# A one-core GNN layer kernel: 12 whole steps in a new order, single-step loads, and a rebuilt last stage

### What is the reference?

```python
xn = layernorm(x)
# GAT layer 1: 8 heads, h = xn @ W1[head]; e = leaky_relu(a_s.h[src] + a_d.h[dst]); softmax over dst; sum of alpha*h[src]
h1 = elu(gat(xn, W1, a_src1, a_dst1, b1, concat=True))           # 128 x 6144
gnn = gat(h1, W2, a_src2, a_dst2, b2)                            # 6144 -> 768, one head
# linear attention: 12 heads of 64, features relu(proj_mat . t)/16 + 0.001 of q and k
mix = performer(xn @ qkv_w.T + qkv_b) @ proj_w.T + proj_b
x = x + gnn + mix
out = x + gelu(layernorm(x) @ w_in.T + b_in) @ w_out             # hidden width 48
```

### Which lines change?

What it does, part by part:

- Loads are of one step each, into twelve buffers. The edge lists go onto SyncE's queue between the first loads, and the small arrays, the vectors of the heads and the arrays of the last stage get new places.
- q, k and v follow head 0 and not head 2. Whole steps are 0 to 4, 38, 42, 48, 54, 57, 61 and 65: 12 in place of 22; 108 are split. Stages and pairs have new distances.
- GpSimd makes no one-hots. VectorE makes all in eight two-source operations of 1024 bf16 elements, two columns side by side, and takes over clearing and constants. The counts stand behind step 4.
- The normalised rows are turned in three pieces, and the first step can start behind the first piece's copy.
- Single small operations go: the diagonal of the source scores, the negation of the maximum, the added epsilon, the Relu ahead of elu's exponential.
- Behind step 100 TensorE sums the columns of w_in, and VectorE makes centred weights (twice, for two row halves).
- In the last stage the un-normalised residual rows are turned and multiplied with the centred weights; the result is multiplied by 1/sigma, which TensorE spreads over a row. The residual rows are put into PSUM by an identity matmul (keep_rows), and the second product is two matmuls of 64 rows (HALF_ROWS), one for each half of the columns, onto them. ScalarE and VectorE copy a half each and each half has its store, on two queues. The 11 fillers are gone.

```diff
-STEPS_PER_LOAD = 3
-QKV_AFTER = 3
+STEPS_PER_LOAD = 1
+QKV_AFTER = 1
 GROUPS = ([("head", h, TB) for h in range(QKV_AFTER)] + [("q", 0, TB), ("k", 1, TB), ("v", 2, TB)]
           + [("head", h, TB) for h in range(QKV_AFTER, HEADS)] + [("layer2", 0, HEADS * TB), ("out", 0, TB)])
 STEPS = [(g, j) for g, (_, _, n) in enumerate(GROUPS) for j in range(n)]
...
-RAW = 4
+RAW = 12
...
-WHOLE = (0, 1, 2, 3, 4, 7, 8, 9, 10, 12, 13, 15, 18, 22, 24, 28, 30, 36, 48, 58, 64, 65)
+WHOLE = (0, 1, 2, 3, 4, 38, 42, 48, 54, 57, 61, 65)
...
-WARM_START, WARM_END = 13, 11
+WARM_START, WARM_END = 13, 0
...
-HEAD_AT = dict(zip(STAGES, (1, 2, 6, 6, 6, 7, 7, 8, 10, 9, 11, 12, 13, 14, 16, 19)))
-BESIDE_AT = dict(zip(STAGES, (1, 2, 5, 4, 5, 6, 6, 7, 9, 8, 10, 10, 13, 14, 16, 19)))
-TAIL_AT = dict(zip(STAGES, (0, 1, 2, 2, 3, 3, 6, 5, 6, 6)))
+HEAD_AT = dict(zip(STAGES, (1, 14, 17, 17, 17, 18, 17, 19, 21, 20, 22, 22, 24, 25, 28, 30)))
+BESIDE_AT = dict(zip(STAGES, (1, 2, 7, 7, 8, 9, 9, 10, 12, 11, 13, 14, 16, 16, 19, 21)))
+TAIL_AT = dict(zip(STAGES, (0, 1, 2, 2, 2, 3, 6, 5, 5, 5)))
...
-PAIR_STARTS = (41, 53, 65, 71, 78, 92)
...
-HOT_BEFORE_LO, HOT_BEFORE_SPLITS, HOT_REST_AT = 10, 19, 2
-COUNT_AT, COUNTED_AT = 10, 11
...
+PAIR_STARTS = (30, 35, 45, 51, 57, 63)
...
+FFN_LOADS_AT, CENTRE_AT = 86, 100
+HALF_ROWS = P // 2
+HOT_RUN, HOT_PAIR, SINGLE_LOADS = 8, 2, 0
+HOT_BEFORE_LO, HOT_BEHIND_LO = 2, 6
+PIECES = ((0, 1), (1, 3), (3, TB))
+COUNT_AT, COUNTED_AT, SCALED_AT = 4, 11, 17
+ROWS_AFTER, SMALLS_AFTER, VECS_AFTER, FIRST_VECS_AFTER = 7, 19, 14, 18
+ROW_SPLIT_AT, LOW_ROWS_AT = 4, 7
...
-            nc.gpsimd.iota(column[:, :], [[1, P]], base=0, channel_multiplier=0,
-                           allow_small_or_imprecise_dtypes=True).then_inc(const_ready, 1)
             nc.gpsimd.memset(minus_half[:, :], -0.5).then_inc(const_ready, 1)
...
+            nc.gpsimd.memset(minus_one[:, :], -1.0).then_inc(const_ready, 1)
             nc.gpsimd.memset(ones[:, :], 1.0).then_inc(const_ready, 1)
-            nc.gpsimd.memset(row_sb[:, :], 0.0).then_inc(rows_clear, 1)
...
-            pool.wait_ge(edges_landed, 32)
-            nc.gpsimd.tensor_copy(endf[:, :, :], ends[:, :, :]).then_inc(endf_ready, 1)
-            pool.wait_ge(endf_ready, 1)
-            for c in range(SRC_BEFORE_RSTD):
-                nc.gpsimd.tensor_scalar(hot[:, 0, c, :], column[:, :], endf[:, 0, c:c + 1], None, ALU.is_equal)
-            pool.wait_ge(var_ready, 1)
-            nc.gpsimd.tensor_tensor(rstd[:, :], vpe[:, :], minus_half[:, :], ALU.pow).then_inc(rstd_ready, 1)
-            for c in range(SRC_BEFORE_RSTD, SRC_BY_POOL):
-                last = nc.gpsimd.tensor_scalar(hot[:, 0, c, :], column[:, :], endf[:, 0, c:c + 1], None, ALU.is_equal)
-            last.then_inc(hot_src_ready, 1)
-            pool.wait_ge(var_ready, 2)
-            nc.gpsimd.tensor_tensor(rstd[:, :], vpe[:, :], minus_half[:, :], ALU.pow).then_inc(rstd_ready, 1)
+            nc.gpsimd.iota(column[:, :, :], [[1, P], [0, HOT_PAIR]], base=0, channel_multiplier=0,
+                           allow_small_or_imprecise_dtypes=True).then_inc(column_ready, 1)
+            for n in range(2):
+                pool.wait_ge(var_ready, n + 1)
+                nc.gpsimd.tensor_tensor(rstd[:, :], vpe[:, :], minus_half[:, :], ALU.pow).then_inc(rstd_ready, 1)
+                if n == 0:
+                    pool.wait_ge(qkT_psum, 2)
+                    nc.gpsimd.memset(w_cent[:, :, :], 0.0).then_inc(clear_parts, 1)
...
-            for a in range(2):
-                act.wait_ge(xT_psum, a + 1)
-                nc.scalar.copy(xT[:, 3 * a:3 * a + 3, :].rearrange("p t n -> p (t n)"), wk[:, a, 0:HALF]).then_inc(xT_f_ready, 1)
-            nc.scalar.copy(halves(xT_hi[:, :, :].rearrange("p t n -> p (t n)")), blocks(wk)).then_inc(xT_hi_ready, 1)
+            for k, (t0, t1) in enumerate(PIECES):
+                act.wait_ge(xT_psum, k + 1)
+                piece = small[:, 0:P] if k == 0 else wk[:, k - 1, 0:(t1 - t0) * P]
+                nc.scalar.copy(xT[:, t0:t1, :].rearrange("p t n -> p (t n)"), piece).then_inc(xT_f_ready, 1)
+            act.wait_ge(xT_f_ready, len(PIECES))
+            nc.scalar.copy(xT_hi[:, :, :], xT[:, :, :]).then_inc(xT_hi_ready, 1)
...
-            nc.scalar.activation(expo[:, 0:1], ident[:, 0:1], ACT.Gelu)
+            nc.scalar.activation(mrec[:, 0:1], ident[:, 0:1], ACT.Gelu)
             for a in range(2):
-                act.wait_ge(ynT_psum, a + 1)
-                nc.scalar.copy(et[:, a * HALF:(a + 1) * HALF], wk[:, a, 0:HALF]).then_inc(ynT_ready, 1)
+                act.wait_ge(x2T_psum, a + 1)
+                nc.scalar.copy(et[:, a * HALF:(a + 1) * HALF], wk[:, a, 0:HALF]).then_inc(x2T_ready, 1)
             act.wait_ge(ffn1_psum, 1)
-            act.wait_ge(ffn_landed, 16 * 3)
-            nc.scalar.activation(f_hid[:, :], small[0:HID, 0:P], ACT.Gelu, bias=b_in_sb[:, 0:1], scale=1.0).then_inc(gelu_ready, 1)
+            nc.scalar.copy(f_sum[:, :], small[:, 0:P]).then_inc(f_sum_ready, 1)
+            act.wait_ge(f_pre_ready, 1)
+            nc.scalar.activation(f_hid[:, :], f_pre[:, :], ACT.Gelu, bias=b_in_sb[:, 0:1], scale=1.0).then_inc(gelu_ready, 1)
+            act.wait_ge(ffn2_psum, 1)
+            nc.scalar.copy(yt[:, 0:HALF], acc[1 - G_OUT % 2][:, 0, 0:HALF]).then_inc(low_half_ready, 1)
+            act.wait_ge(low_half_ready, 1)
+            act.dma_start(out[:, 0:HALF], yt[:, 0:HALF]).then_inc(stored, 16)
 
 
...
+            def hot_run(n):
+
+                a, r = n // (EC // HOT_RUN), n % (EC // HOT_RUN)
+                pairs = HOT_RUN // HOT_PAIR
+                like = [P, pairs, P, HOT_PAIR]
+                ends_of_run = endf[:, a, r * HOT_RUN:(r + 1) * HOT_RUN].rearrange("p (u c) -> p u c", c=HOT_PAIR)
+                nc.vector.tensor_tensor(hot[:, a, r * pairs:(r + 1) * pairs, :, :], column[:, :, :].unsqueeze(1).broadcast_to(like),
+                                        ends_of_run.unsqueeze(2).broadcast_to(like), ALU.is_equal).then_inc(hot_ready, 1)
...
-                link(nc.vector.tensor_tensor(x_sb[:, cols], acc[G_OUT % 2][:, a, 0:HALF], x_sb[:, cols], ALU.add))
-            for a in range(2):
-                last = nc.vector.bn_stats(stats[:, a, :], x_sb[:, a * HALF:(a + 1) * HALF])
+                nc.vector.tensor_tensor(hf[:, cols], acc[G_OUT % 2][:, a, 0:HALF], x_sb[:, cols], ALU.add).then_inc(res_ready, 1)
+                dve.wait_ge(res_ready, a + 1)
+                last = nc.vector.bn_stats(stats[:, a, :], hf[:, cols])
             link(last)
-            norm(x_sb, hf, 2, yn_ready)
-            for a in range(2):
-                cols = slice(a * HALF, (a + 1) * HALF)
-                dve.wait_ge(ffn2_psum, a + 1)
-                nc.vector.tensor_tensor(yt[:, cols], acc[1 - G_OUT % 2][:, a, 0:HALF], x_sb[:, cols],
-                                        ALU.add).then_inc(fin_ready, 1)
+            spread()
+            dve.wait_ge(f_sum_ready, 1)
+            dve.wait_ge(rstd_row_psum, 1)
+            nc.vector.tensor_tensor(f_pre[:, :], f_sum[:, :], plane[:, 0:P], ALU.mult).then_inc(f_pre_ready, 1)
...
+            for k, (t0, t1) in enumerate(PIECES):
+                pe.wait_ge(xn_ready, k + 1)
+                for t in range(t0, t1):
+                    to = small[:, 0:P] if k == 0 else wk[:, k - 1, (t - t0) * P:(t - t0 + 1) * P]
+                    last = nc.tensor.transpose(to, xn[:, t * P:(t + 1) * P], ident[:, :])
+                last.then_inc(xT_psum, 1)
...
+                if i == CENTRE_AT:
+                    pe.wait_ge(ffn_landed, 16 * 5)
+                    for t in range(TB):
+                        last = nc.tensor.matmul(small[:, 0:HID], ones[:, :], w_in_sb[:, t, :], start=(t == 0), stop=(t == TB - 1))
+                    last.then_inc(sums_psum, 1)
...
             keep_warm(WARM_END)
-            pe.wait_ge(ffn_landed, 16 * 3)
-            take_wk(ynT_ready, 2)
-            turn_halves(hf, yn_ready, ynT_psum)
+            take_wk(x2T_ready, 2)
+            def keep_rows(a):
+
+                nc.tensor.matmul(acc[1 - G_OUT % 2][:, a, 0:HALF], ident[:, :], hf[:, a * HALF:(a + 1) * HALF], start=True, stop=False)
+
+            for a in range(2):
+                pe.wait_ge(res_ready, a + 1)
+                for t in range(3 * a, 3 * a + 3):
+                    last = nc.tensor.transpose(block(wk, t), hf[:, t * P:(t + 1) * P], ident[:, :])
+                last.then_inc(x2T_psum, 1)
+                if a == 0:
+                    keep_rows(0)
+            pe.wait_ge(centred, 2)
             for t in range(TB):
                 if t % 3 == 0:
-                    pe.wait_ge(ynT_ready, 1 + t // 3)
-                last = nc.tensor.matmul(small[0:HID, 0:P], w_in_sb[:, t, :], et[:, t * P:(t + 1) * P],
+                    pe.wait_ge(x2T_ready, 1 + t // 3)
+                last = nc.tensor.matmul(small[:, 0:P], w_cent[:, t, :], et[:, t * P:(t + 1) * P],
                                         start=(t == 0), stop=(t == TB - 1))
```

(20 more changed lines are left out.)

243 lines of the change are left out of this document (129 added, 114 removed).

### What does the profiler show before the change?

One profiled execution on the slowest core, in us unless ns is written; L12 is line 12 of the kernel. 1 busy time (PEld: TensorE's weight loads), 2 busy tenths in 40 slices (PEclk: granted clock), 3 DMA queues, 4 the chain that ended last, 5 costly groups with the idle time before them and its releaser, 6 DMA issues.

```text
span 190.1 us, 3035 instructions
## 1 busy us (share of the span) xinstructions
PE 180.6 (95%) x1057; PEld 160.6 (84%) x1057; DVE 159.2 (84%) x326; ACT 135.2 (71%) x241; POOL 14.6 (8%) x29
## 2 busy tenths in 40 slices
...
GB/s 192 369 421 357 386 406 400 340 391 335 254 257 311 301 406 414 351 353 367 320 346 328 296 278 268 393 292 219 333 292 409 332 300 234 394 3 0 0 0 83
DMA packets 18802, 55.75 MB, mean 293 GB/s; under 512 B 1450, under 2 KB 2218, under 8 KB 18788
## 3 DMA queue, kind: packets, MB, share of 16 engines
...
q10 hardware_dynamic: 432, 0.23, 0.4%
...
HBM read 55.17 MB, written 0.39 MB: 292 GB/s over the span
## 4 chain that ended last, share of the span: by engine, by line
issue 85%; POOL 7%; DMA 3%; PE 2%; DVE 1%; ACT 0%; ACTq 0%; POOLq 0%
POOL scratch L302 6%; DMA ends<-in_dst_dram 3%; PE acc L798 1%; PE small L793 1%; POOLq L96 0%; POOL scratch L298 0%; DVE yt L605 0%; POOL rstd L300 0%; PE wk L621 0%; DVE hf L453 0%; ACT et L430 0%; ACTq L318 0%; ACTq L317 0%; ACT f_hid L433 0%; POOL endf L295 0%
## 5 line engine op out<-in xcount | busy, mean ns | idle before, releaser
L479 DVE TENSOR_TENSOR w_lo<-raw,w_hi 128x768 fp32r<-128x768 f32 x98 | 88.9, 952 | 4.9 <-ACT w_hi L315 4.8
L315 ACT CAST w_hi<-raw 128x768 fp32r<-128x768 f32 x98 | 78.7, 842 | 15.2 <-DMA raw<-in_w_dram 11.1
L684 PE MATMUL acc<-raw,xT 128*128 128x384 f32 x88 | 30.8, 487 | 0.2 <-ACT xT L325 0.2
L684 PE MATMUL acc<-w_hi,xT_hi 128*128 128x384 f32 x88 | 26.0, 376 | 0.0
L684 PE MATMUL acc<-w_hi,hid_hi 128*128 128x384 f32 x96 | 25.7, 349 | 0.0
L684 PE MATMUL acc<-w_hi,hid_lo 128*128 128x384 f32 x96 | 24.4, 335 | 0.0
L684 PE MATMUL acc<-w_lo,hid_hi 128*128 128x384 f32 x96 | 24.4, 335 | 0.0
L684 PEld LDWEIGHTS acc<-raw,xT 128*128 128x128 f32 x88 | 16.1, 191 | 8.4 <-ACT xT L325 0.4
L684 PE MATMUL acc<-w_hi,xT_lo 128*128 128x384 f32 x88 | 22.5, 335 | 0.0
L684 PE MATMUL acc<-w_lo,xT_hi 128*128 128x384 f32 x88 | 22.4, 336 | 0.0
L513 DVE CUSTOM_DVE_ANT_0 qk<-h,vecs 128x768 f32<-128x768 f32 x18 | 17.1, 952 | 0.8 <-ACT h L336 0.8
...
## 6 DMA issues: line engine op xcount, KB each, us to landing
...
out_dram<-yt SPq DMA_DIRECT2D x2, 192.0 KB, 1.9
x_sb<-in_x_dram ACTq DMA_DIRECT2D x1, 192.0 KB, 3.2
x_sb<-in_x_dram SPq DMA_DIRECT2D x1, 192.0 KB, 3.0
```

What stands on the lines that cost most here:

```text
L315: nc.scalar.copy(w_hi[:, n % PARTS, :], raw_of(s)).then_inc(hi_done, 1)
L479: nc.vector.tensor_tensor(w_lo[:, n % PARTS, :], raw_of(s), w_hi[:, n % PARTS, :].bitcast(F32), ALU.subtract).then_inc(lo_done, 1)
L684: last = nc.tensor.matmul(bank[:, a, 0:HALF], left, right[:, a * HALF:(a + 1) * HALF], start=opens and k == 0, stop=closes and k == len(pa ...
```

### How fast was the old version?

| | us |
|---|---|
| median of 3 runs (192.0 to 192.09) | 192.0 |
| the profiled execution, its own time | 191.82 |
| its span from first to last instruction | 190.1 |
| TensorE busy | 180.6 (95%) |
| VectorE busy | 159.2 (84%) |
| ScalarE busy | 135.2 (71%) |
| DMA, mean rate | 293 GB/s |

### Did it help?

The edit saved 3.3% of the run time.

The changed kernel takes 185.57 us (median of 4 runs, 185.43 to 186.0), the kernel before 192.0. The ratio is 0.967, 95% interval 0.965 to 0.969: 6.4 us faster. Predicted were 185.8 us and a range of 184.0 to 189.3. The profiled run took 185.43 us, its span is 183.6, against 190.1 before.

What follows compares the result with a forecast made beforehand. TensorE (PE) was taken as the bound, VectorE (DVE) close behind. The terms -2.1 - 2.7 + 1.5 - 0.3 - 2.6 sum to -6.2: 185.6 us profiled, 185.8 median; range 184.0 to 189.3.

Steps and rivals of the forecast that it cites:

- Start, -2.1: Up to step 0: it starts at 7.65 in place of 9.78, a gain of 2.1 us (1.6 to 2.6).
- the fast end: VectorE's one-hots behind step 4: 0.69 us per 1024-element operation, six runs end at 13.8 as PE arrives, no wait.
- Rival 1: One-hots at one element a cycle: PE waits 3.2 us behind step 4, 189.0 us; chance 0.15.
- Steps, -2.7: Ten steps change from whole (1.31 us) to split (1.04 us) on PE: 2.7 us gained.
- Other PE work 0 (-1 to +1.5): PE work only moved: costs nothing while w_lo's lead stays; -1 for waits removed, +1.5 for new ones.
- Rival 2: DVE's order between steps 49 and 75: a lead 1 to 2 us less loses as much, 187.3 us; chance 0.1.
- Column sums, +1.5: Behind step 100 on PE: six fp32 matmuls, 12 records, add 1.5 us unhidden (1.2 at the tightest pace).
- Last steps, -0.3: Layer 2's attention transpose moves ahead of step 119, removing PE's 0.35 us wait: 0.3 us gained.
- Tail, -2.6: From the last aggregation: copies done at 7.4 us against 10.23, 2.6 us gained (1.9 to 2.8).
- Rival 3: The clock falls in the tail without the 11 fillers: records at half pace, +2.4 us, 188.2; chance 0.05.
- Rival 4: Single-step loads have their own cost: nothing lost up to 1.24 us each, 192.3 us at 1.30; chance 0.05.
- Rival 5: Steps 5 to 37: w_hi and w_lo wait for data, 0 to 1 us lost, inside the range; no separate chance.

Runs made afterwards that it cites:

- column sums: The changed kernel with the column sums as one matmul of 288 columns and a VectorE reduction, not six matmuls of 48: 184.60 us.
- ten whole steps: The changed kernel with ten of its split steps between 8 and 35 made whole again, 22 whole in all: 187.08 us.
- five of the seven whole steps kept: The changed kernel with one matmul for the column sums and steps 38 and 65 split as well: 184.52 us.
- nine-filler run: The changed kernel with 9 and not 13 fillers at the start: 185.98 us.
- slow layout: The changed kernel with the one-hots of a run laid out column by column (HOT_PAIR 1 in place of 2): 189.48 us.
- other distances: The changed kernel with the shorter stage distances of the kernel before in the stretch of heads: 196.3 us.
- five whole steps: The changed kernel with the seven whole steps from 38 to 65 split as well, leaving only 0 to 4 whole: 187.97 us.
- one row half: The changed kernel with both halves of the last product on the same 64 rows: 185.68 us.
- old last stage: The changed kernel with the last stage as before (normalise, then turn; 48-row products; 11 fillers; no column sums): 186.97 us.

### Why was the prediction right, and where it was not?

- **What bounds it: right.** PE is busy 70.00 of 70 us, and where DVE has room the kernel follows PE's records (column sums; ten whole steps but for 0.4 us).
- **Start, -2.1: right in kind, 0.3 too much.** The working had the fillers end at 6.95 (6.7 to 7.4); they ended at 7.45, since the pace doubled late, at 7.18. That step was mis-sized and is not a constant: in the run with five of the seven whole steps kept, the same 26 filler records took 4.77 us, and step 0 stood at 7.52. The other profiles lie between that and 8.20. "Fillers and no longer POOL gate the transposes" held for the run of after; the nine-filler run shows no gain from fewer fillers.
- **One-hots: the fast end, taken against the bf16 row of L460, was right**, 0.685 us for a forecast 0.69. The slow layout takes 1.22 us. The Trainium skill, "VectorE: DVE Perf Modes", section "What auto-detection actually checks", gives the pace of two elements to 16-bit tensors of unit step; both runs agree, since the slow layout reads its innermost element again and so has no unit step, while a repeat further out (each pair, 128 times) did no harm. Rival 1 (0.15) was priced at 3.2 us and costs 3.9, because the counts behind the wait run at a lower clock.
- **Steps, -2.7: over by 0.2.** Steps 0 to 119 without the sums give -1.17 - 1.35 = -2.5, 0.25 a step. The working divided (7.60 - 1.04) by 5 to 1.31, and that has step 0's slower start in it (1.39); the others take 1.29.
- **Other PE work 0 (-1 to +1.5): right in the sum, but the reasoning was too thin.** It watched only w_lo's lead, which in the new order fell to 0.11 us ahead of step 27; the 0.2 us that PE lost in that step it lost to ScalarE's copy of attention. The waits that threaten are those on the shared buffer wk, 9.4 us of them with other distances. DVE was indeed close behind (65.0 of 70 us): two further whole steps can be split for 0.3 us, and no more. Rival 2 did not occur in this order, but in that of five whole steps it costs 4.2 us against PE's sum, through DVE's small stages and not through w_lo.
- **Column sums, +1.5: nearly**, 1.35, between the price and the tight pace of 1.2 that the prediction gave as its lower bound.
- **Last steps, -0.3: more**, -0.53; the transpose waited 0.22 us for att and the copy ran beside step 119.
- **Tail, -2.6: nearly**, -2.96, with the last copy done 7.22 us behind the aggregation for a forecast 7.4. The forecast's "done 0.64 later" for one row half was right for the copy (0.62) and wrong for the end of the span (0.2), because the stores then took longer. Behind the last copy the prediction kept the old kernel's 12.94 - 10.23 = 2.71; it is 2.76, so the saving lies all ahead of it.
- **Rival 3**, the clock in the tail, did not occur: from 172 to 180.9 us PE has 7.87 us of work in 8.9, and the 12 records of the first product take 1.67 us for the 1.51 of before, far from twice. Rival 4 did not occur: behind 31 us nothing waits for a load. Rival 5, roundings that wait for data between steps 5 and 37, did: 0.26 us at step 19 here, within its 0 to 1, and 1.5 in the profile of the old last stage, beyond it.
- The errors partly cancelled: 0.3 too much gain at the start and 0.2 on the steps, against 0.15 (sums), 0.2 (last steps) and 0.4 (tail) too little. That the total lies within 0.3 is in part luck.
